# Two more score rows of every sixteen as one whole-array matmul each, in a graph attention layer

### Which function is being tuned?

```
x: [8192, 256], adj: [8192, 8192], 8 heads of 32
hx = relu-layernorm(x);  h = (hx @ W.T).reshape(n, H, D)
s_src = einsum('nhd,hd->nh', h, a_src);  s_dst = einsum('nhd,hd->nh', h, a_dst)
attn = s_src[:, None, :] + s_dst[None, :, :] + adj[:, :, None] * We[:, 0] + be
attn = where(adj[:, :, None] > 0, attn, -inf);  attn = softmax(leaky_relu(attn, 0.2), axis=1)
out = x + einsum('ijh,jhd->ihd', attn, h).reshape(n, H * D) + hx @ Wr.T + br
```

### What was edited?

In the odd one of every two rounds, two of the six rows that went as four 32-column matmuls go as one 128-column matmul: the row of head 6, which follows the whole row of head 3, and the row of head 5, which ends the round and is followed by the next round's whole row of head 0.

```diff
+            def next_row_whole(r, k, at, h, half):
+                pe.wait_ge(e_ready, r * 8 + (k + 1))
+                add_row_whole(at % 8, h, half)
+
@@ in one_round
                 if of_two is not None:
-                    next_row(r - 1, 7, i - 2, 6, of_two)
+                    (next_row_whole if i % 2 else next_row)(r - 1, 7, i - 2, 6, of_two)
...
                 if of_one is not None:
-                    next_row(r, 4, i - 1, 5, of_one)
+                    (next_row_whole if i % 2 else next_row)(r, 4, i - 1, 5, of_one)
```

### What did one profiled run look like?

One profiled execution on the slowest core, in us unless ns is written; L12 is line 12 of the kernel. 1 busy time (PEld: TensorE's weight loads), 2 busy tenths in 40 slices (PEclk: granted clock), 3 DMA queues, 4 the chain that ended last, 5 costly groups with the idle time before them and its releaser, 6 DMA issues. The chain is left out here.

```text
span 5784.8 us, 167373 instructions
## 1 busy us (share of the span) xinstructions
PE 5722.5 (99%) x60322; PEld 2176.9 (38%) x60322; DVE 5626.2 (97%) x8689; ACT 5414.9 (94%) x6408; POOL 5327.2 (92%) x1183
## 2 busy tenths in 40 slices
PE   7999999999999999999999999999999999999998
PEld 6433333333333333333333333333333333333333
DVE  5899999999999999999999999999999999999998
ACT  4799999999999999999999999999999999999998
POOL 4699999999999999999999999999999999999997
PEclk9999999999999999999999999999999999999999
DMA  5322222222222222222222222222222222222221
GB/s 175 90 72 80 78 79 78 77 78 79 85 71 79 79 76 85 73 84 78 72 85 77 79 78 77 78 79 78 77 86 71 77 85 72 84 78 72 85 76 59
DMA packets 337353, 465.72 MB, mean 81 GB/s; under 512 B 30849, under 2 KB 204033, under 8 KB 337153
## 3 DMA queue, kind: packets, MB, share of 16 engines
q1 hardware_dynamic: 337152, 463.03, 27.1%
HBM read 436.22 MB, written 26.74 MB: 80 GB/s over the span
## 5 line engine op out<-in xcount | busy, mean ns | idle before, releaser
L896 DVE SCALAR_TENSOR_TENSOR ps<-bank,table,work 128x512 f32<-128x512 f32 x8192 | 5501.2, 743 | 51.7 <-PE bank L1147 15.2
L607 ACT ACTIVATE ps<-ps,shift 128x1024 f32<-128x1024 f32 x4096 | 4426.7, 1144 | 245.7 <-DVE ps L896 245.4
L483 POOL TENSOR_TENSOR work<-ps 128x2048 f32<-128x2048 f32 (+1 forms) x512 | 2356.7, 4603 | 299.0 <-ACT ps L607 271.6
L1164 PE MATMUL bank<-ps,table 128*32 128x512 f32 x16384 | 2172.8, 595 | 0.0
L1147 PE MATMUL bank<-drow,sel 128*32 128x512 bf16 x24580 | 1993.7, 380 | 10.4 <-DVE ps L896 7.2
L435 POOL TENSOR_SCALAR pen<-raw 128x2048 bf16<-128x2048 f32 x257 | 1820.6, 7084 | 25.2 <-issue 3.6
L1147 PEld LDWEIGHTS bank<-drow,sel 128*32 128x32 bf16 x24580 | 691.5, 97 | 1961.0 <-DVE ps L896 1204.1
L1169 PE MATMUL bank<-ps,unit_col 128*8 128x512 f32 x8320 | 1144.5, 592 | 0.2 <-PEq L1301 0.2
L439 POOL TENSOR_TENSOR raw<-raw,pen 128x2048 f32<-128x2048 f32 x257 | 1060.4, 4126 | 0.0
L1153 PE MATMUL bank<-drow,sel 128*128 128x512 bf16 x2047 | 788.4, 385 | 1.8 <-ACT work L600 1.7
L1164 PEld LDWEIGHTS bank<-ps,table 128*32 128x32 f32 x16384 | 474.3, 109 | 411.1 <-issue 173.0
(11 more groups left out here) (120 smaller groups left out, 591.0 us busy)
## 6 DMA issues: line engine op xcount, KB each, us to landing
raw<-in_adj_dram SPq DMA_DIRECT2D x257, 1024.0 KB, 5.3
table<-table_dram SPq DMA_DIRECT2D x512, 272.0 KB
ps<-in_x_dram SPq DMA_DIRECT2D x8, 1024.0 KB, 12.2
table_dram<-resid SPq DMA_DIRECT2D x64, 128.0 KB, 1.7
resid_dram<-result SPq DMA_DIRECT2D x64, 128.0 KB, 1.8
sel<-col_dram SPq DMA_DIRECT2D x512, 12.0 KB
resid<-resid_dram SPq DMA_DIRECT2D x16, 512.0 KB, 5.4
out_dram<-result SPq DMA_DIRECT2D x16, 512.0 KB, 4.3
```

The lines of the kernel that those rows point to most:

```text
L483: gp.tensor_tensor(dsum[:, s % 2, lo - 4:hi - 4, :], ps[:, lo:hi, 2 * v, :], ps[:, lo:hi, 2 * v + 1, :], ALU.add).then_inc(paired, 2)
L607: nc.scalar.activation(two, two, ACT.Exp, bias=shift[:, h:h + 1], scale=scales[h]).then_inc(p_ready, 1)
L896: v.scalar_tensor_tensor(ps[:, PLACE[h], 2 * v_half + at % 2, :], V[at % 4][:, :], table[:, at // 2, at % 2, C + h:C + h + 1], tbl[:, at % ...
L1164: return mm(NUM[m // G][g:g + D, :], table[:, at, j, h * D:(h + 1) * D], ps[:, m, 2 * v + j, :], start=fresh, stop=False, skip_group_check ...
```

### How long did it take before?

| what | value |
|---|---|
| time, median of 3 runs | 5786.08 us (5786.01 to 5787.0) |
| profiled execution: time, span | 5786.59 us, 5784.8 us |
| TensorE matmul busy | 5722.5 us (99%), 60,322 matmuls |
| VectorE busy | 5626.2 us (97%) |
| ScalarE busy, GpSimd busy | 5414.9 us (94%), 5327.2 us (92%) |
| VectorE idle ahead of its scores (L896) | 51.7 us in all |
| VectorE, 12 scores one after the other from 3004.09 | 8.00 us in all, 0.742 us each, overlapping |
| granted TensorE clock, 200 to 5000 us | 1.00 |

### What did the forecast say?

TensorE was taken to bound the kernel; new orders of 3.05 us against 3.03 and 3.04 add 0.03 us a pair, 15 us over 512 pairs. The forecast was 5799 us, slightly slower, range 5778 to 5812.

### What happened to the run time?

New time over old: 1.002, so close to no change.

The changed kernel took 5798.01 us (median of 14 runs, 5797.04 to 5800.11) against 5786.05 us (14 runs): a ratio of 1.002, 95% interval 1.0013 to 1.0027, or 12.0 us more. The profiled execution's span went from 5784.8 to 5796.1 us.

A forecast was written before the change was run, and what follows sets the result against it.

The forecast's parts named there:

- TensorE bounds the kernel: Where the change acts, two rounds take 10.80 us on TensorE, with no hole that a wait would explain.
- VectorE is close behind: VectorE needs 10.56 us for two rounds' sixteen scores; it can't hide a longer TensorE or give back much.
- The streaming of a row stays, and each round keeps its two changeovers: In converted rows, streaming of about 0.22 us stays; changeovers between groups and whole array only move by one row.
- The price per pair: Either new order costs 3.05 us against 3.03 and 3.04 before: 0.03 us a pair, 15 us over 512 pairs.
- an f32 set right against a whole row: At the changeover, an f32 set next to a whole row seems a little dearer than a bf16 row there.
- The way to the other side: Four matmuls cost more at the changeover than one: 0.02 us saved per row, 20 us, 5766 us; faster given 0.15.

### Why the prediction held, and which step of it was off

The prediction was 5799 us, slightly slower; measured were 5798.0 us, 12.0 us or 0.2% more.

**The main cause.** After a whole-array matmul TensorE goes back to four groups of 32 columns that run side by side, and stays with them for a stretch, up to the next whole row. What comes first in the stretch sets its cost; all times here are from one start to the next in the traces. If a bf16 row comes first, the four groups start 10 to 11 ns apart, first to fourth, and the f32 set behind it (four products, eight matmuls) takes 858 ns. If the f32 set itself comes first, it takes 882 ns, the groups start 20 ns apart, and they stay so until the next whole row, which then comes 9 ns later. The row of head 6 was the bf16 row that stood first in every second stretch. As a whole row it no longer does. Whole row, row of head 6 and f32 set took 309 + 226 + 858 ns before and take 216 + 309 + 882 now, which is 14 ns more, and with the 9 at the end 23 ns a pair of rounds. 512 pairs make 11.8 us. Three runs show it. With the row of head 6 alone converted the kernel took 5797.3 us, 11.2 more than before; with the row of head 5 alone converted 5785.6, no change; and with no row converted, but a bf16 row put first in the other stretches too, 5778.1, 8.2 us faster. The same rule would give 12 us there. The rest went to a wait: 476 of the rows that were put first start 54 to 56 ns after the end of a VectorE score, some 4 us later in all than the stream would let them.

**"TensorE bounds the kernel" was right.** With scores and exponentials over half of the columns, VectorE's busy share of the main stage fell from 99% to 66%, and the pair of rounds stayed at 10.800 us. The changed kernel with the same halving was 12.0 us slower than that one, so the added time is no wait for another engine. That VectorE is close behind, and would not let the kernel gain much from a shorter TensorE, was right too: it took some 4 us of the 12 that the bf16 row in front could give.

**"The streaming of a row stays, and each round keeps its two changeovers" was right.** A whole row between other whole work takes 216 ns from start to start, a row as four matmuls among others also 216 ns. Three matmuls and three weight loads less per row bought nothing. The Trainium skill, "TensorEngine Tiling (Array Packing)", section Key Properties, says that a change of tiling mode drains TensorE. The trace agrees: from a whole row to groups it is 309 ns against 216 from whole to whole, and a row ahead of a whole row takes 322 against 216. These two prices are paid at every change of shape, and this change left their number alone.

**The price per pair, "0.03 us", was a little too high, and its split was wrong.** The prediction put the new order together from pieces of the trace before, read to 0.01 us: 1.64 + 0.22 + 1.19 = 3.05 us, against 3.03 and 3.04 for the two old orders. It gave 15 us where 11.8 to 12.0 is right, since the two differences, read as 0.02 and 0.01, are 0.014 and 0.009 in the tabulated distances. That the size came out so well is partly luck. With each difference read to a hundredth, the 0.03 us could as well have stood for 0.01 or 0.05, that is for 5 us or for 26, and the prediction itself held zero for possible. Its sum gives 5801 us, which it lowered to 5799 without a reason. The step that failed is the reading that "an f32 set right against a whole row" is dearer on either side. It is dearer only behind a whole row. Ahead of one, f32 set, whole row and whole row take 1408 ns up to the transposes (the kernel with the row of head 5 alone converted), and f32 set, bf16 row and whole row 1407 (the kernel before). The hundredth in the stretch from an odd round into an even one was real, but it had nothing to do with the row of head 5 that is converted there. It was carried over from the other end of the same stretch of groups, through the wider spacing. A sum from neighbouring pieces can't show that. It includes it by luck, because the pieces were taken from stretches that begin with an f32 set, as all do after the change.

**The way to the other side,** that four matmuls cost more at the changeover than one and each converted row saves 0.02 us, was wrong: with the row of head 5 alone converted, some 512 rows saved 0.5 us in all, within the error (ratio 0.9990 to 1.0008).

### What carries over to other kernels?

- Where 128-column and 32-column matmuls alternate on a saturated TensorE, count the changes of shape and look at which instruction comes first after each. Folding four concurrent matmuls into one is worth nothing by itself (216 ns either way); an f32 set at the head of a stretch, in place of a bf16 row, cost 23 ns here, and putting a bf16 row ahead of it in every stretch gave 8.2 us of 5786.
- A reordering for TensorE must be checked against the engine just behind it: one row moved back by an f32 set made the engines wait for each other and cost 107 us.
- For effects of a few ns, tabulate the distances from start to start by neighbours over the whole trace instead of subtracting two lines, and compare also stretches that the edit doesn't touch.

### What did the runs show of the hardware?

- The spacing of the four column groups is set by the first work after a whole-array matmul and is then kept: 10 to 11 ns from first to fourth start behind a bf16 row, 20 ns behind an f32 set, within 2 ns in about 500 stretches each of the kernel before, through some ten units. The next whole-array matmul comes 9 ns later behind the wider spacing, as much as the fourth group starts later. A wait for another engine ends the wider spacing: with the f32 set put first in every stretch, the bf16 rows that waited 0.19 us for VectorE, and all work behind them in the stretch, had 10 ns again. The Trainium skill, "TensorE: Matmul & The Clock Gate", section Measured speedup vs the span model, gives about 4 ns of issue for each further tile. This trace agrees for the bf16 start (11 ns for three steps, 3.7 each) and differs for the f32 start (20 ns, 6.7 each). What in an f32 set makes it wider was not tried.
- Matmul records can be missing in a pattern. All whole rows of the kernel before are in its trace; in the changed one 3,070 weight loads have 2,050 matmuls, and TensorE's busy share falls from 99% to 96%, a hole in the record and no idle time. The kernel before with half of the scores left out has the same 60,322 weight loads as the kernel before, and 59,300 matmul records.
